# Counting edges in groups of 512, with the head products and logits moved into the count

### Which function is being tuned?

```python
# N, E, D, H, C = 1250 nodes, 20000 edges, 768, 4 heads of 192; the layers l = 0..2 have weights of their own
x1 = relu(layernorm(x) @ W_ah + b_ah)
for l in range(3):                       # graph attention; self loops are added to the edges
    h = (x1 @ W[l]).reshape(N, H, C)
    as_n, ad_n = (h * a_src[l]).sum(-1), (h * a_dst[l]).sum(-1)     # logits
    e = leaky_relu(as_n[src] + ad_n[dst], 0.2)
    p = exp(e - segment_max(e, dst)[dst])
    alpha = p / (segment_sum(p, dst)[dst] + 1e-16)
    xs[l] = relu(segment_sum(alpha[:, :, None] * h[src], dst).reshape(N, H * C) + b[l])
x = x + relu(concatenate(xs, axis=1) @ W_out + b_out)
x = x + expert_ffn(layernorm(x))         # top 2 of 8 experts, with a capacity
```

### Which lines change?

Groups have 512 edges in four tiles: 20000 // 512 + 20 = 59 groups, 236 tiles. `SUM_AFTER` puts the 24 logit-weight sums of layers two and three after groups 4 to 15 and 19 to 30, and three head passes follow the next group each time; other groups have one, and groups 32 to 49 have a logit pass in place of it. Two head passes precede the transposes of each mask. SP loads the first two logit rows ahead of the third layer's weights. Sixteen maxima of layer three are made before the first exponent; before, eight followed it.

```diff
-GROUP = 2
+GROUP = 4
...
-        H_COUNTED = H_FIRST + -(-NG // KT)
+        SUM_AFTER = {4 + n if n < 2 * KT else 7 + n: 2 * KT + n for n in range(4 * KT)}
+        LOGITS_FROM = 32
+
+        def passes_after(g):
+            if LOGITS_FROM <= g < LOGITS_FROM + 3 * KT:
+                return 0
+            return 3 if g - 1 in SUM_AFTER else 1
+
+        PASSES = [0]
+        for g_ in range(NG):
+            PASSES.append(PASSES[-1] + passes_after(g_))
+        MASK_PASSES = 2
+        H_COUNTED = H_FIRST + -(-PASSES[NG] // KT)
+        H_MASKED = H_FIRST + -(-(PASSES[NG] + MASK_PASSES * NT) // KT)
+        UV0_AT = 42
...
-        PRODUCT_LEAD = -2
-        PRODUCT_AFTER = {10 + 3 * n + (4 if n >= 2 * KT else 0): 2 * KT + n for n in range(4 * KT)}
...
+        LOGIT_BANKS = (2, 3, 5)
-        M2_BEFORE = 8
+        M2_BEFORE = 16
...
-            sp.wait_ge(s_h, 2 * NT)
-            load_w(2)
             sp.wait_ge(s_lre, 3)
             sp.dma_start(logit_rows[:, :], Lr[:, :]).then_inc(s_lrd, 16)
...
-            for j in range(HEADS + 3):
+            for j in range(2):
+                load_row(j)
+            sp.wait_ge(s_h, 2 * NT)
+            load_w(2)
+            for j in range(2, HEADS + 2):
                 load_row(j)
             store_uv(0)
...
             load_head(0)
-            for j in range(HEADS + 3, 2 * HEADS + 2):
+            for j in range(HEADS + 2, 2 * HEADS + 2 + M2_BEFORE // NT):
                 load_row(j)
...
+            def h_passes(p0, p1):
+                for p in range(p0, p1):
+                    h_half(H_FIRST + p // KT, [p % KT])
+
+            def logit_pass(q):
+                c, k = divmod(q, KT)
+                c0, cn = CHUNKS[c]
+                mm = pe.matmul(PS[0:2 * HEADS_ALL, LOGIT_BANKS[c], 0:cn], wa[:, k, :], x1T[:, k, c0:c0 + cn],
+                               start=(k == 0), stop=(k == KT - 1))
+                if k == KT - 1:
+                    mm.then_inc(s_lr, 1)
...
-                h_half(H_FIRST + g // KT, [g % KT])
-            for k in range(NG % KT, KT):
-                h_half(H_FIRST + NG // KT, [k])
+                if g == LOGITS_FROM:
+                    pe.wait_ge(s_wa, LAYERS)
+                if LOGITS_FROM <= g < LOGITS_FROM + 3 * KT:
+                    logit_pass(g - LOGITS_FROM)
+                h_passes(PASSES[g], PASSES[g + 1])
...
-            for s in range(masked, NT):
+            for s in range(NT):
+                h_passes(PASSES[NG] + MASK_PASSES * s, PASSES[NG] + MASK_PASSES * (s + 1))
                 mask_transposes(s)
+            h_passes(PASSES[NG] + MASK_PASSES * NT, KT * (H_MASKED - H_FIRST))
...
-            i = H_COUNTED
+            i = H_MASKED
...
-            while i < 3 * HU // 4 + 3:
+            while i < UV0_AT:
                 h_half(i)
                 i += 1
             uv_transposes(0, 0)
...
-                if g in PRODUCT_AFTER:
-                    logit_weights(PRODUCT_AFTER[g])
-                if g % KT == KT - 1:
-                    h_store(H_FIRST + g // KT)
+                if g in SUM_AFTER:
+                    logit_weights(SUM_AFTER[g])
+                while stored < H_FIRST + PASSES[g + 1] // KT:
+                    h_store(stored)
+                    stored += 1
+                if LOGITS_FROM <= g < LOGITS_FROM + 3 * KT and (g - LOGITS_FROM) % KT == KT - 1:
+                    logit_store((g - LOGITS_FROM) // KT)
...
-                if g - PRODUCT_LEAD in PRODUCT_AFTER:
-                    logit_products(PRODUCT_AFTER[g - PRODUCT_LEAD])
+                if g + 1 in SUM_AFTER:
+                    logit_products(SUM_AFTER[g + 1])
...
-            exponent(0)
-            issued = 1
             for n in range(M2_BEFORE):
                 neighbour_max(2 * M2 + n)
             done = M2_BEFORE
+            exponent(0)
+            issued = 1
```

More of the change, by code:

```diff
@@ L430, in _ @@
                 load_head(head)
-                if head in (3, 5):
-                    load_row(2 * HEADS + head // 2 + 1)
+                if head == 3:
+                    load_row(3 * HEADS - 1)
                 if head % 2 == 0 and head >= 4:
@@ L637, in h_half @@
                 b = (l + 1) % 2
-                if t == 0 and c == 0:
+                if t == 0 and c == 0 and 0 in ks:
                     pe.wait_ge(s_w[b], 16 * (l // 2 + 1))
@@ L677, in mask_transposes @@
                     for k in range(5):
-                        mm = pe.transpose(PSB[0:T, 4 + half, k * 126:k * 126 + T],
+                        mm = pe.transpose(PSB[0:T, half, k * 126:k * 126 + T],
                                           maskb[s % 2][:, (5 * half + k) * T:(5 * half + k + 1) * T], identb[0:T, 0:T])
@@ L681, in _ @@
             pe.wait_ge(s_cev, 2 * NG)
[L682 to L692, removed]
-            for s in range(masked, NT):
+            for s in range(NT):
+                h_passes(PASSES[NG] + MASK_PASSES * s, PASSES[NG] + MASK_PASSES * (s + 1))
                 mask_transposes(s)
+            h_passes(PASSES[NG] + MASK_PASSES * NT, KT * (H_MASKED - H_FIRST))
             pe.wait_ge(s_lre, 3)
             for t in range(NT):
-                mm = pe.transpose(PS[0:T, 3, t * 24:(t + 1) * 24], Lr[:, t * T:(t + 1) * T],
+                mm = pe.transpose(PS[0:T, 4, t * 24:(t + 1) * 24], Lr[:, t * T:(t + 1) * T],
                                   ident[0:2 * HEADS_ALL, 0:2 * HEADS_ALL])
             mm.then_inc(s_lc, 1)
-            i = H_COUNTED
+            i = H_MASKED
             def uv_transposes(l, b0):
@@ L978, in _, with logit_store @@
                 h_store(i)
+            def logit_store(c):
+                c0, cn = CHUNKS[c]
+                act.wait_ge(s_lr, c + 1)
+                act.activation(Lr[:, c0:c0 + cn], PS[0:2 * HEADS_ALL, LOGIT_BANKS[c], 0:cn], ACT.Copy).then_inc(s_lre, 1)
             act.wait_ge(s_gb, 1)
             bucket_of = group_bucket(0)
+            stored = H_FIRST
             for g in range(NG):
@@ L984, in _ @@
                     bucket_of = group_bucket(g + 1)
-                if g in PRODUCT_AFTER:
-                    logit_weights(PRODUCT_AFTER[g])
-                if g % KT == KT - 1:
-                    h_store(H_FIRST + g // KT)
[L989 to L993, removed]
+                if g in SUM_AFTER:
[5 more added lines that the diff above has]
+                    logit_store((g - LOGITS_FROM) // KT)
+            for i in range(stored, UV0_AT):
                 h_store(i)
             uv_store(0, 0)
-            for i in range(3 * HU // 4 + 3, HU - 3):
+            for i in range(UV0_AT, HU - 3):
                 h_store(i)
@@ L1305, in _ @@
                         v.tensor_scalar(NEG[:, 5 * half_:5 * half_ + 5, t * T:(t + 1) * T],
-                                        PSB[0:T, 4 + half_, 0:630].rearrange("p (k n) -> p k n", k=5)[:, :, 0:T],
+                                        PSB[0:T, half_, 0:630].rearrange("p (k n) -> p k n", k=5)[:, :, 0:T],
                                         1.0, BIG, ALU.subtract, ALU.mult).then_inc(s_neg, 1)
@@ L1323, in uv_columns @@
                     v.wait_ge(s_lc, 1)
-                    link(v.tensor_copy(logitc[:, :, :], PS[0:T, 3, 0:240].rearrange("p (t c) -> p t c", c=24)))
+                    link(v.tensor_copy(logitc[:, :, :], PS[0:T, 4, 0:240].rearrange("p (t c) -> p t c", c=24)))
                 ad = logitc[:, :, (2 * l + 1) * HEADS:(2 * l + 2) * HEADS]
```

### What did one profiled run look like?

One profiled execution on the slowest core, in us unless ns is written; L12 is line 12 of the kernel. 1 busy time (PEld: TensorE's weight loads), 2 busy tenths in 40 slices (PEclk: granted clock), 3 DMA queues, 4 the chain that ended last, 5 costly groups with the idle time before them and its releaser, 6 DMA issues.

```text
span 1442.4 us, 18281 instructions
## 1 busy us (share of the span) xinstructions
PE 1282.3 (89%) x6649; PEld 1067.9 (74%) x6649; DVE 998.4 (69%) x2004; ACT 562.7 (39%) x1206; POOL 119.9 (8%) x123
## 2 busy tenths in 40 slices
PE   3989888789999979999999999999899996799993
PEld 2544544454555558899988999989899996798893
DVE  6999777656599499999998889865433346444440
ACT  4232576760111134454545454553111111455451
POOL 3100000000000000000000000000000000254551
PEclk8999999999999989999999999999999997799996
DMA  8000401000422432224231824215333333698965
GB/s 241 24 1 1 169 17 44 17 22 12 171 86 87 147 103 56 70 63 127 65 117 34 312 68 134 84 56 135 89 110 85 108 85 119 168 225 183 234 123 139
DMA packets 94032, 148.95 MB, mean 103 GB/s; under 512 B 32730, under 2 KB 62762, under 8 KB 93878
## 3 DMA queue, kind: packets, MB, share of 16 engines
q1 hardware_dynamic: 71553, 111.84, 25.0%
q0 software_dynamic: 7040, 22.50, 7.8%
q10 hardware_dynamic: 15348, 13.44, 3.0%
HBM read 107.55 MB, written 44.05 MB: 105 GB/s over the span
## 4 chain that ended last, share of the span: by engine, by line
PE 55%; DVE 19%; DMA 9%; issue 6%; ACT 6%; POOL 2%; ACTq 2%; SPq 1%; POOLq 0%; DVEq 0%
PE PS L739 17%; PE PS L814 12%; PE PS L643 11%; DVE pr L1359 4%; DVE junk L1316 4%; DVE tt L1351 3%; PE PS L658 2%; DMA wslot<-token_weights,weightI 2%; PE PS L616 2%; DVE put L1237 2%; PE PS L849 2%; ACT wjunk L902 2%; PE PS L851 2%; PE PS L850 2%; ACT CT L967 2%
## 5 line engine op out<-in xcount | busy, mean ns | idle before, releaser
L739 PE MATMUL PS<-hs,pr 125*125 125x193 f32 x2400 | 406.8, 330 | 21.5 <-DVE pr L1359 15.3
L739 PEld LDWEIGHTS PS<-hs,pr 125*125 125x125 f32 x2400 | 394.3, 189 | 31.1 <-issue 16.1
L643 PE MATMUL PS<-W,x1T 128*125 128x384 f32 x720 | 255.3, 496 | 1.1 <-ACT x1T L928 0.7
L1004 ACT ACTIVATE ex<-tt,as 125x1250 f32<-125x1250 f32 x120 | 158.0, 1344 | 117.7 <-DVE tt L1351 117.7
L1316 DVE CUSTOM_DVE_ANT_0 junk<-asB,NEG 125x1250 bf16<-125x1250 f32 x120 | 168.4, 1455 | 46.7 <-DMA asB<-logit_rows 46.5
L643 PEld LDWEIGHTS PS<-W,x1T 128*125 128x125 f32 x720 | 132.8, 192 | 73.7 <-issue 2.5
L1359 DVE SCALAR_TENSOR_TENSOR pr<-ex,CT 125x1250 f32<-125x1250 f32 x120 | 174.6, 1456 | 15.8 <-ACT ex L1004 12.0
L1351 DVE SCALAR_TENSOR_TENSOR tt<-uB,as,vB 125x1250 f32<-125x1250 f32 x120 | 181.6, 1514 | 0.0
L1449 DVE TENSOR_TENSOR EBl<-EBs,EBh 128x375 fp32r<-128x375 f32 x60 | 32.9, 550 | 124.9 <-ACT EBh L1058 124.7
L658 PEld LDWEIGHTS PS<-oh_dst,oh_src 128*125 128x125 f16 x392 | 46.7, 141 | 84.8 <-ACT CT L967 73.0
L658 PE MATMUL PS<-oh_dst,oh_src 128*125 128x313 f16 x392 | 76.8, 321 | 30.4 <-ACT CT L967 30.0
(11 more groups left out here) (206 smaller groups left out, 1824.8 us busy)
## 6 DMA issues: line engine op xcount, KB each, us to landing
W1s<-in_L_ffn_W_dram SPq DMA_DIRECT2D x8, 1536.0 KB, 11.5
h_rows<-hsbuf ACTq DMA_DIRECT2D x60, 187.5 KB
hs<-h_rows SPq DMA_DIRECT2D x12, 937.5 KB
emb_t<-embT SPq DMA_DIRECT2D x6, 1875.0 KB, 13.9
EBs<-emb_t SPq DMA_DIRECT2D x60, 187.5 KB, 3.8
asB<-logit_rows SPq DMA_DIRECT2D x12, 625.0 KB, 5.4
uB<-uv_rows SPq DMA_DIRECT2D x12, 625.0 KB
vB<-uv_rows SPq DMA_DIRECT2D x12, 625.0 KB
```

Source lines behind the costliest of these rows:

```text
L643: mm = pe.matmul(PS[0:T, 6 + i % 2, 0:HALF], x1T[:, k, t * T:(t + 1) * T], W[b][:, k, c * HALF:(c + 1) * HALF], start=(k == 0), stop=(k == ...
L739: mm = pe.matmul(PS[0:T, b, r * 256:r * 256 + CP], pr[u % DEPTH][:, dt * T:(dt + 1) * T], hs[head % 2][:, st, :], start=(st == 0 and r == ...
L1004: act.activation(ex[u % DEPTH][:, :], tt[u % DEPTH][:, :], ACT.Exp, bias=as2[:, u:u + 1]).then_inc(s_ex, 1)
```

### How long did it take before?

| what | before |
|---|---|
| median of 3 runs | 1437.8 us (1437.16 to 1442.79) |
| profiled execution, its time / its span | 1444.17 us / 1442.4 us |
| PE / DVE / ACT busy | 1282.3 / 998.4 / 562.7 us |
| count matmuls (L658), 392 | 76.8 us busy, 30.4 idle before them, most for ACT's store of the counts (L967) |
| count stores (L967), 196 | 73.8 us busy, 46.1 idle before them |
| head products (L643), 720 matmul records | 255.3 us busy |
| one-hots (L1272, L1273), 196 each | 49.8 and 74.5 us busy, 23.3 idle before them, for PE |
| neighbour maxima (L1316), 120 | 168.4 us busy, 46.7 idle before them, for the broadcast logit rows |
| exponents (L1351) and products with the counts (L1359), 120 each | 181.6 and 174.6 us busy |

### What happened to the run time?

Change in run time: -1.3%.

The changed kernel takes 1419.8 us (median of 4 runs, 1417.38 to 1421.78), against 1438.62 us for the kernel before on the same chip: ratio 0.987, 95% interval 0.985 to 0.989. That is 18.8 us less, where 25 were predicted; the time lies in the predicted range.

The account below looks back on a forecast made before the run. PE and VectorE were taken to share the limit up to attention, and VectorE to set the pace in attention while maxima are mixed in. 1437.8 - 16 (earlier attention) - 9 (shorter attention) = 1413 us, range 1399 to 1428.

Parts of the forecast that it names:

- the predicted range: Whole kernel: 1399 to 1428 us, held 8 times in 10, around a forecast of 1413 us.
- The limit: Up to attention: PE and VectorE share the limit, reaching attention together, VectorE held by a broadcast row landing in 12.5 us.
- 504 us for the start of attention: Start of attention: about 504 us, 16 earlier than 520, after VectorE's wait for row seven and eight more maxima.
- Counting 15 us shorter (147 for 162): Edge counting: 147 us, from 24 sum groups at 3.1 us, 35 others at about 1.9, and start-up.
- Counting starts 6 us later: Before counting: 160 puts, each 40 ns longer than 374 ns because they span 236 columns, add 6 us.
- 499 by the forecast: End of the head products on PE: about 499 us, 19 earlier.
- Attention starts when the later of PE and VectorE is ready: Start of attention: PE's head products end at about 499 us, VectorE is ready later, so about 504 us.
- Nine us out of attention: Attention: eight maxima leave it; units take 3.67 us with maxima and 3.42 without, saving 9 us.
- The way to the other side: Counting: VectorE cannot run ahead, one-hots take 630 ns a pair, counting 190 us, kernel about 1450 us; slower: 0.07.
- The sum of 25 us: Whole kernel: 16 us from attention's earlier start and 9 us out of attention, from 1437.8 to 1413 us.

### Why was the prediction nearly right, and where it was not?

The main cause of the gain is that the first layer's exponent rows leave PE 42 us earlier (427.5 us in place of 469.1), because the next logit row that VectorE needs is loaded behind them, and attention waits for the neighbour maxima that VectorE makes from it. PE's last run of head products ahead of these rows starts 8 us earlier (342.2 for 350.0 us), and is 34 us shorter: 22 halves of a head product in place of 30. Two edits do most of it. The transposes of the exponent rows were moved ahead of six of these halves: with that alone undone they came 23 us later and the kernel took 1444.4 us, which is slower than before. And PE has made more head products by then, in its waits while edges are counted: with one pass after each group in place of three beside a logit-weight sum, counting was hardly shorter (150 us in place of 153), the transposes came 30 us later and the kernel took 1446.4 us. So with either of the two undone the gain is gone, and their effects can't be added to 18.8 us. That VectorE starts its maxima 38 us earlier (338.3 for 376.9 us), for the earlier masks, logits and first two logit rows, was no gain by itself: it then stands 28.9 us for the waiting row, and with groups of 256 edges, where it started 24 us later, attention began at the same time (512.8 us). What the earlier logits are worth alone was not measured.

Of the 42 us only 16 reached VectorE's first product with the counts. Behind the row stood 36 maxima where 18 had been, and 18 more at 1.38 us are 25 us: ten because one row fewer goes ahead of the exponent rows, eight because sixteen maxima of layer three precede attention. The ten could have been made in the 28.9 us in which VectorE waited: with that row issued ahead of the exponent rows the kernel took 1406.5 us, 13 us less than as changed. With the eight back in attention, and the first exponent ahead of the maxima as before, it took 1413.5 us, so that sixteen maxima in this place cost 6 us, of which a part is the wait of PE told below.

Point by point:

- *The limit.* It was said that PE and VectorE reach attention together, VectorE held up by a row behind other loads. That was the limit after the change too. The waiting row and eight extra maxima were in the forecast, and its 504 us for the start of attention is where VectorE had made its maxima (503.9 us, 522.3 before). Attention's first matmul came later, at 512.8 us in place of 525.3.
- *Counting 15 us shorter (147 for 162), from fewer hand-overs and from passes beside the sums.* The size was near, the reason half wrong: from the first count matmul to the last it took 153 us in place of 164, 11 us shorter. About 4 us of what is missing is likely a wait that was left out: VectorE's first product for the logit-weight sums stood 5.1 us for the second layer's weights, and PE then 4.1 us for one-hots (not tested by a run). Fewer hand-overs were no net gain: with groups of 256 the kernel took 1417.8 us, the masks starting 24 us later with 39 more head passes made. The passes beside the sums were needed for the gain: 1446.4 us without them.
- *Counting starts 6 us later, for the wider put (the 160 instructions that VectorE makes ahead of counting).* Mis-sized: 11 ns a put were measured, not 40 (385 for 374 ns), and the first count matmul stood 1.6 us later (1.6 to 3.7 us over the six traces with the wider put). With the point above it cancels, which is luck: the masks were forecast 9 us earlier and came 9.6 us earlier, and left to themselves the head products ended at 498.7 us (measured with ScalarE's stores put first), 499 by the forecast.
- *Attention starts when the later of PE and VectorE is ready.* This step failed. The head products and the first exponent were taken as two chains that only meet at attention, but ScalarE joins them: its first exponential stands ahead of the last three head stores, so a late exponent holds PE's banks. PE waited 12.8 us, the head products ended at 513 us, and VectorE's third exponent, which waits for them, lost 4.2 us. With the stores put first attention's first matmul came 4.0 us earlier and the kernel took 1417.5 us: the stall is worth some 2 to 4 us, the rest is hidden behind VectorE. The Trainium skill, "Perfetto Trace Analysis", in the section on TensorE instructions, says that ScalarE takes its instructions strictly in order, and the trace agrees: two head stores whose data was there stood behind one exponential for which ScalarE idled 18.3 us.
- *Nine us out of attention, at 3.67 us a unit with maxima mixed in and 3.42 without.* The size was right: 435.4 us became 425.7 us, and 434.8 with the eight maxima put back. The unit times do not give it. The 3.42 us were taken from a stretch that runs to 1000 us, and attention's last matmul stands at 960.7; by attention's own matmuls (20 records a unit) a unit took 3.69 us up to 740 us and 3.57 us behind it, so no run shows the 3.42. What the runs show is that VectorE, 97 to 98% busy while maxima are mixed in, before and after, had eight maxima of 1.38 us less to make there, 11 us.
- *The way to the other side, a count of 190 us on VectorE.* It did not come. The forecast added the durations of a pair of one-hots, 630 ns, but they overlap in VectorE: pairs of 254 and 380 ns start every 0.46 us (at 210.05, 210.50 and 210.96 us in its timeline). VectorE was busy for 128 of 152 us.

The sum of 25 us and the 24 us between the two profiled executions agree better than they should: by the medians the gain is 18.8 us. What the remaining 6 us are was not traced to a term and stays open. The stretch from attention's last matmul to the end, which no edit touches, took 473.6 to 481.7 us in the eight traces, longest in that of the kernel before, so that a few us between any two executions are not the change's. In the traces attention began 12.5 us earlier and took 9.7 us less.

### What carries over to other kernels?

Follow the chain of waits to the resource that starts the next stage, here one broadcast row behind a store and a load on the issuing queue, and count what stands behind it: here, of 42 us gained upstream, 16 arrived, since 25 us more of maxima stood behind that point. Before moving work ahead of a stage's first instruction, look in the order of every engine for what stands behind that instruction, since a third engine can pass the delay back to one that had nothing to do with it. Work put into proven waits costs little (48 passes made counting 3 us longer); coarser hand-overs that take away those places can cancel their own saving.

### What did the runs show of the hardware?

TensorE's granted clock fell while PE stood still for the bank. The windows of the changed kernel around that wait:

```profile
480.00:494.00 14.00, 14.00 (x45) 8.07 (x43) 13.57 (x26) 0.98 (x2) 0.00 (x0) 1.00 0.28 87
495.00:507.00 12.00, 0.00 (x0) 0.00 (x0) 11.82 (x16) 1.57 (x2) 0.00 (x0) 0.58 0.16 53
507.00:513.00 6.00, 5.81 (x13) 3.31 (x14) 1.46 (x1) 0.63 (x2) 0.00 (x0) 0.70 0.21 64
513.00:520.00 7.00, 7.00 (x49) 6.75 (x48) 6.16 (x6) 5.03 (x7) 0.00 (x0) 1.00 0.18 47
```

It was full (2.4 GHz) before, 0.58 in the idle stretch, so mostly at 1.2 GHz, and 0.70 as work began again: the half of a head product that followed took 5.8 us in place of 3.9, and a wait of 12.8 us cost PE 15. The half behind the wait, in the changed kernel and with the exponent rows at their old place:

```profile
507.19 5.81 PE L658 MATMUL PS<-W,x1T 128*125 128x384 f32 x12 [12.82 <-ACT hsbuf L971]
...
530.20 6.57 PE L658 MATMUL PS<-W,x1T 128*125 128x384 f32 x12 [36.12 <-ACT hsbuf L971]
```

With groups of 256 edges it took 6.56 us behind a wait of 13.6 us, no less than behind 36.1 us, so the price isn't set by the length of the wait alone. With the head stores put first, where PE waited 10.1 us at the start of attention, the first unit of attention paid instead: its 20 matmul records took 5.1 us, and 3.4 in the changed kernel. The other surprise is the broadcast row: 625 KB landed in 3.7 to 13.7 us over its twelve loads, 5.1 us in the median, and the one on the chain took 12.4 us, issued behind the three loads of the first head.
